# Full-word products in the local pass of a two-layer graph network, and the norms' clamp on VectorE

## The chip, the cores and the metric

The kernel runs on one core of a Trainium2 chip. The metric is the device time of one execution in microseconds; the number of a kernel is the median of its runs. The engines are PE (TensorE, matrix products), DVE (VectorE), ACT (ScalarE), POOL (GpSimd) and SP (the sync engine, which here only issues DMAs). Each engine works through its own list of instructions in order and waits at semaphores for the others.

## The reference, cut to what matters

There are 50000 nodes with 128 features and 25000 edges. The first layer is a graph convolution, a norm, four Runge-Kutta stages of a residual function with two convolutions each, and a last convolution; a second layer (attention) follows.

```
def _l2norm(x):
    return x / jnp.maximum(jnp.sqrt(jnp.sum(x * x, axis=-1, keepdims=True)), EPS)
def _gcn_conv(x, W, b, src, dst, dinv):
    h = x @ W
    agg = jax.ops.segment_sum(h[src] * norm[:, None], dst, ...)
    return agg + (dinv * dinv)[:, None] * h + b
x = _l2norm(_gcn_conv(node_embedding, W1, b1, ...))
def f(z):
    z1 = _l2norm(_gcn_conv(z, Wf1, bf1, ...))
    return _gcn_conv(z1, Wf2, bf2, ...) + z
k1 = f(x); k2 = f(x + 0.5 * k1); k3 = f(x + 0.5 * k2); k4 = f(x + k3)
x = x + (k1 + 2.0 * k2 + 2.0 * k3 + k4) / 6.0
return _gcn_conv(x, W2, b2, ...)          # then x + this, layer norm, attention layer
```

A node that no edge points to has only itself in each convolution, so its whole way through the first layer is ten products of its own row with a bias: W1, then Wf1 and Wf2 four times, then W2.

## The kernel before

The kernel has four parts one after the other: `prepare` (sorts the nodes into those that edges point to and the others), `local_pass`, `coupled_stages` (the nodes with edges, stage by stage) and `attention`. The change is in `local_pass` and in `split_weights` (line 687), which the local pass calls first to load the weights.

The local pass takes the nodes without incoming edges, in 200 tiles of 128 nodes, two tiles at a time ("a step"), four such pairs ("groups") side by side, so a block is 8 tiles and there are 25 blocks. A group passes through ten layers: "first" (W1), "mid" and "end" (Wf1 and Wf2) four times, "last" (W2). The steps of a block stand in a ring of 40 places q. Even places hold layers 0 to 4 of block b, odd places layers 5 to 9 of block b - 1, so that a group's next layer comes eight places later. Places 0 to 7 are "first" and "mid" (all with a norm), 8 to 31 alternate a "mid" with an "end", and 32 to 39 alternate "end" and "last". Steps that end in a norm are 20 of 40 (`normed`), and those that need a reciprocal root are 24 of 40 (`rooted`: the four of "last" end in a layer norm).

`staggered` (line 133) writes each engine's list: at turn t of the ring, each of its functions runs for place t minus its lag, in the order of the list it is given. What a step does, with its lag:

- PE: `turn` (0) transposes the pair (line 999, four 128x128 transposes), waiting for the layer before (eight places back); `multiply` (2) forms the product.
- ACT: `high` (0) copies the transposed pair out of the bank as fp32r, a reduced 32-bit type (line 1030); `scale` (6) multiplies by the reciprocal root (line 1053); `begin_rest` (1) starts the remainder; `square` (4) sums the squares (line 1063).
- DVE: `normalise` (6, "last" only, line 1077); `low` (1) subtracts the fp32r copy from the bank, giving the low part (line 1085); `add_rest` (3) adds what an "end" needs (one update at r = 1, 2, line 1097; three at r = 3, line 1104); `take` (3) adds bias or remainder to the product and empties the bank (lines 1130, 1135, 1147); `build` (0) makes part of a table for a later stage (lines 1159, 1166).
- POOL: `gather_x` (0) gathers the input of "first" (line 888, two indirect DMAs); `invert` (12): for a rooted step a clamp of the sums of squares (line 897; or the epsilon added to the variance, line 901) and the power -1/2 (line 905), then, in 36 of the 40 places, one DMA of `edge_tables`, a list of 786 small indirect DMAs that the coupled stages need (lines 652 to 680). The list of POOL and that of SP are written out in full; PE, ACT and DVE loop over two blocks.
- SP stores each layer's result and loads what the remainder needs.

A product of two 32-bit operands is made of three fp32r products:

```
for x, w in ((hi, w_hi), (hi, w_lo), (lo, w_hi)):
    for k in range(ks):
        last = nc.tensor.matmul(out, x(k), w[:, k, :], ...)
```

so a "mid" or "end" step has 12 matmuls of 128x256 (line 741), and an "end" also two with the bias row (line 744). The weights' high and low parts are made once by `split_weights` (lines 707 and 719). The coupled stages do the same product on whole 32-bit words with `full_product` (line 751).

## Time and profile before

| | us |
|---|---|
| time, median of 3 runs (7415.68 to 7420.93) | 7418.45 |
| span of the profiled execution | 7463.9 |
| PE busy | 6262.2 (84%) |
| VectorE busy | 6114.0 (82%) |
| ScalarE busy | 3838.3 (51%) |
| GpSimd busy | 4840.9 (65%) |

The profiled execution is one run under the profiler. A share of busy time is an average over all parts, and the parts have different limits. Register, branch, semaphore and DMA-issuing instructions are not counted as busy. A matmul's row shows a duration that overlaps the next one's; the distance from start to start is what it costs.

### The profile page before, as it was taken

What the parts mean: (1) busy time and instruction counts of PE and PEld (TensorE: products, weight loads), DVE (VectorE), ACT (ScalarE), POOL (GpSimd) and SP (SyncE); (2) the same over time, 40 slices, a digit from 0 to 9 for tenths busy, and PEclk for the clock granted to TensorE, in tenths of its full rate; (3) what the DMA queues carried; (4) which work ended last, traced back from release to release, by engine and by line L of the source; (5) the groups of instructions that cost most, each with busy time, mean ns of one, the idle gap of its engine ahead of it and who ended that gap; (6) DMA issues with size and microseconds to landing.
All of it is one profiled execution on the core that took longest, in us unless ns stands there. A gap on an engine that the chain in (4) does not pass through costs nothing. (4 is left out here: it accounts for less than half of the span.)

```text
span 7463.9 us, 156875 instructions
## 1 busy us (share of the span) xinstructions
PE 6262.2 (84%) x37260; PEld 5197.7 (70%) x37260; DVE 6114.0 (82%) x15796; ACT 3838.3 (51%) x10696; POOL 4840.9 (65%) x5469
## 2 busy tenths in 40 slices
PE   7699889899999657989989998999888765877776
PEld 3588888888889436867766676667666554865664
DVE  8588778787888777889879977997799887878887
ACT  6466666666666576733661166116622233654443
POOL 0488888888873576855776577657744565546665
PEclk8799999999999899999999999999999998988998
DMA  0365555554444466879779977997799765543432
GB/s 2 102 165 161 161 160 158 162 161 152 146 145 152 146 190 199 247 257 297 229 223 332 329 226 224 331 327 228 230 385 387 259 186 151 152 138 119 125 123 86
DMA packets 981268, 1483.74 MB, mean 199 GB/s; under 512 B 156967, under 2 KB 450705, under 8 KB 980647
## 3 DMA queue, kind: packets, MB, share of 16 engines
q1 hardware_dynamic: 685479, 922.39, 37.2%
q0 software_dynamic: 141504, 309.42, 16.2%
q10 hardware_dynamic: 153664, 244.12, 9.0%
q8 instruction: 333, 5.46, 0.3%
q14 instruction: 288, 2.36, 0.1%
HBM read 902.58 MB, written 573.11 MB: 198 GB/s over the span
## 5 line engine op out<-in xcount | busy, mean ns | idle before, releaser
L1336 PE MATMUL bank<-c_rows,sums_all 128*128 128x256 f32 (+1 forms) x3920 | 1320.9, 420 | 550.5 <-DVE c_rows L1487 304.3
L751 PE MATMUL bank<-wf_w,c_xt 128*128 128x256 f32 x6272 | 1615.0, 381 | 2.0 <-DVE y L1545 2.0
L1381 ACT ACTIVATE c_xt<-bank 128x512 f32<-128x512 f32 (+1 forms) x980 | 556.8, 568 | 1586.6 <-issue 831.0
L1307 POOL DMA_INDIRECT c_rows<-t_tab,src_pair x784 | 870.2, 1110 | 705.6 <-PE bank L1336 546.2
L1336 PEld LDWEIGHTS bank<-c_rows,sums_all 128*128 128x128 f32 x3920 | 633.9, 194 | 984.7 <-DVE c_rows L1487 478.7
L751 PEld LDWEIGHTS bank<-wf_w,c_xt 128*128 128x128 f32 x6272 | 1133.7, 191 | 127.0 <-ACT c_xt L1381 3.5
L1487 DVE SCALAR_TENSOR_TENSOR c_rows<-bank,carry,c_rows 32x256 f32<-32x256 f32 (+1 forms) x1950 | 913.7, 469 | 274.3 <-PE bank L1336 117.6
L1307 POOL DMA_INDIRECT c_rows<-z_tab,src_pair x784 | 770.7, 983 | 293.3 <-issue 189.5
L1085 DVE TENSOR_TENSOR lx_lo<-bank,lx_hi 128x512 fp32r<-128x512 f32 (+1 forms) x1000 | 658.6, 659 | 260.6 <-ACT lx_hi L1030 217.4
L1030 ACT ACTIVATE lx_hi<-bank 128x512 fp32r<-128x512 f32 (+1 forms) x1000 | 569.4, 572 | 580.4 <-PE bank L999 418.6
L741 PE MATMUL bank<-wf_hi,lx_hi 128*128 128x256 f32 x3200 | 725.0, 309 | 62.7 <-issue 49.4
L1501 DVE SCALAR_TENSOR_TENSOR c_u<-bank,lead,c_own 128x256 f32<-128x256 f32 x1764 | 758.5, 467 | 0.3
L1413 ACT ACTIVATE c_squares<-y,c_root_deg 128x256 f32<-128x256 f32 x980 | 490.2, 501 | 342.4 <-issue 223.5
L741 PE MATMUL bank<-wf_lo,lx_hi 128*128 128x256 f32 x3200 | 659.0, 288 | 0.0
L741 PE MATMUL bank<-wf_hi,lx_lo 128*128 128x256 f32 x3200 | 658.2, 288 | 0.0
L1347 PE MATMUL bank<-ident,c_u 128*128 128x128 f32 x3724 | 578.4, 277 | 0.3 <-DVE c_u L1501 0.3
L741 PEld LDWEIGHTS bank<-wf_hi,lx_hi 128*128 128x128 f32 x3200 | 505.7, 197 | 78.9 <-issue 64.3
L2038 POOL DMA_INDIRECT out_dram<-fl_y,node_of x396 | 394.4, 996 | 241.9 <-DVE fl_y L2356 145.9
L1315 POOL TENSOR_TENSOR c_inv<-c_ss,c_neg_half 128x2 f32<-128x2 f32 x588 | 422.1, 718 | 198.1 <-DVE c_ss L1570 86.1
L1347 PEld LDWEIGHTS bank<-ident,c_u 128*128 128x128 f32 x3724 | 475.4, 144 | 93.8 <-issue 4.5
L741 PEld LDWEIGHTS bank<-wf_lo,lx_hi 128*128 128x128 f32 x3200 | 512.2, 197 | 0.0
L741 PEld LDWEIGHTS bank<-wf_hi,lx_lo 128*128 128x128 f32 x3200 | 511.9, 197 | 0.0
(333 smaller groups left out, 14629.2 us busy)
## 6 DMA issues: line engine op xcount, KB each, us to landing
c_z<-z_tab SPq DMA_DIRECT2D x882, 256.0 KB
z_tab<-lz SPq DMA_DIRECT2D x400, 256.0 KB
t_tab<-lt SPq DMA_DIRECT2D x400, 256.0 KB
z_tab<-y ACTq DMA_DIRECT2D x392, 256.0 KB
c_own<-z_tab SPq DMA_DIRECT2D x392, 256.0 KB
t_tab<-y ACTq DMA_DIRECT2D x392, 256.0 KB
c_own<-t_tab SPq DMA_DIRECT2D x392, 256.0 KB
fl_x<-x_tab SPq DMA_DIRECT2D x396, 128.0 KB
```

What stands on the lines that cost most here:

```text
L741: last = nc.tensor.matmul(out, x(k), w[:, k, :], start=(n == 0), stop=(n == 3 * ks - 1 and not bias))
L751: last = nc.tensor.matmul(out, x(k), w[:, k, :], start=(k == 0), stop=(k == ks - 1 and not bias))
L1030: nc.scalar.activation(x_hi[:, k].rearrange("p k n -> p (k n)")[:, 0:n], psum[k][:, 0:n], ACT.Copy).then_inc(S["high"], 1)
L1085: v.tensor_tensor(x_lo[:, k].rearrange("p k n -> p (k n)")[:, 0:n], psum[k][:, 0:n], x_hi[:, k].rearrange("p k n -> p (k n)")[:, 0:n].bitc ...
L1307: pool.indirect_dma_start(out=rows[:, s, i, 0:win], out_offset=None, in_=source, in_offset=bass.IndirectOffsetOnAxis(ap=m["src_i"][:, t:t ...
L1315: nc.gpsimd.tensor_tensor(inv[:, s, :], ss[:, s, :], m["c_neg_half"][:], ALU.pow).then_inc(S["inverted"], 1)
L1336: nc.tensor.matmul(psum[s % 2][:, i * win:(i + 1) * win], sums[:, j * 2 + i, :], rows[:, s, i, 0:win], start=True, stop=True).then_inc(S[" ...
L1347: last = nc.tensor.transpose(psum[2 + s % 2][:, k * H2 + i * P:k * H2 + (i + 1) * P], u[:, s % 2, i, k * P:(k + 1) * P], ident[:])
L1381: nc.scalar.activation(xt[:, s % 2].rearrange("p k n -> p (k n)")[:, 0:n], psum[2 + s % 2][:, 0:n], ACT.Copy).then_inc(S["copied"], 1)
L1413: last = nc.scalar.activation(m["c_squares"][:, i, :], y[:, s, i, :], ACT.Square, scale=m["c_root_deg"][:, bass.ds(j * 2 + i, 1)], accum_o ...
L1487: v.scalar_tensor_tensor(rows[p0:p0 + 32, s, i, 0:win], before, m["carry"][p0:p0 + 32, bass.ds(j * 2 + i, 1)], rows[p0:p0 + 32, s, i, 0:wi ...
L1501: last = v.scalar_tensor_tensor(u[:, s % 2, i, 0:win], psum[s % 2][:, i * win:(i + 1) * win], m["lead"][:, bass.ds(j * 2 + i, 1)], u[:, s ...
```

## The change

The three fp32r products of the local pass become one product on whole 32-bit words: ScalarE's copy out of the bank (`high`, now `copy`) writes plain fp32, VectorE's `low` goes, PE's `multiply` calls `full_product` with the weights as loaded, and `split_weights` no longer splits them. The bias row of an "end" stays as two fp32r matmuls. The clamp (or the added epsilon) moves from POOL's `invert` to a new function `clamp` of VectorE with lag 5, placed behind `normalise` and ahead of `add_rest` and `take`; POOL keeps the power. The semaphore of the low part is gone: PE's transposes now wait for ScalarE's copy alone before they use a bank again.

```diff
@@ split_weights
             def _(act):
-                act.wait_ge(S["weights_in"], 64)
-                for n, (name, ks, width, _) in enumerate(parts):
-                    last = nc.scalar.activation(m[name + "_hi"][:, 0:ks, :], m[name + "_w"][:], ACT.Copy)
-                last.then_inc(S["w_hi"], 1)
                 act.wait_ge(S["biases_in"], 64)
...
-                for n, (name, ks, width, _) in enumerate(parts):
-                    nc.vector.tensor_tensor(m[name + "_lo"][:, 0:ks, :], m[name + "_w"][:],
-                                            m[name + "_hi"][:, 0:ks, :].bitcast(F32), ALU.subtract)
...
@@ local_pass
-        x_hi = sb("lx_hi", [P, 4, 2, H2], F32R)
-        x_lo = sb("lx_lo", [P, 4, 2, H2], F32R)
+        x_t = sb("lx_t", [P, 4, 2, H2])
...
                 def invert(b, q, odd):
                     h = odd * G + group[q]
-                    if normed[q]:
-                        pool.wait_ge(S["squared"], ph.at("squared", b, q))
-                        nc.gpsimd.tensor_scalar(ss[:, h, :], ss[:, h, :], L2_EPS ** 2, None, ALU.max
-                                                ).then_inc(S["clamped"], 1)
-                    elif rooted[q]:
-                        pool.wait_ge(S["chain"], ph.at("chain", b, q))
-                        nc.gpsimd.tensor_scalar(ss[:, h, :], mv[:, h, :, 1], LN_EPS, None, ALU.add
-                                                ).then_inc(S["clamped"], 1)
                     if rooted[q]:
                         pool.wait_ge(S["clamped"], ph.at("clamped", b, q))
...
                     for i in range(2):
-                        last = product(nc, psum[4 + n][:, i * width:(i + 1) * width],
-                                       lambda k: x_hi[:, n, k, i * P:(i + 1) * P],
-                                       lambda k: x_lo[:, n, k, i * P:(i + 1) * P],
-                                       m[w + "_hi"], m[w + "_lo"], ks,
-                                       (m["ones_r"], m["bf2_parts"]) if kind[c] == "end" else None)
+                        last = full_product(nc, psum[4 + n][:, i * width:(i + 1) * width],
+                                            lambda k: x_t[:, n, k, i * P:(i + 1) * P], m[w + "_w"], ks,
+                                            (m["ones_r"][:], m["bf2_parts"][:]) if kind[c] == "end" else None)
...
-                def low(b, q, odd):
-                    n = H2 if layer[q] == 0 else 2 * H2
-                    k = bank(b, q)
-                    dve.wait_ge(S["high"], ph.at("high", b, q))
-                    v.tensor_tensor(x_lo[:, k].rearrange("p k n -> p (k n)")[:, 0:n], psum[k][:, 0:n],
-                                    x_hi[:, k].rearrange("p k n -> p (k n)")[:, 0:n].bitcast(F32),
-                                    ALU.subtract).then_inc(S["low"], 1)
+                def clamp(b, q, odd):
+                    h = odd * G + group[q]
+                    if normed[q]:
+                        dve.wait_ge(S["squared"], ph.at("squared", b, q))
+                        v.tensor_scalar(ss[:, h, :], ss[:, h, :], L2_EPS ** 2, None, ALU.max
+                                        ).then_inc(S["clamped"], 1)
+                    elif rooted[q]:
+                        dve.wait_ge(S["chain"], ph.at("chain", b, q))
+                        v.tensor_scalar(ss[:, h, :], mv[:, h, :, 1], LN_EPS, None, ALU.add
+                                        ).then_inc(S["clamped"], 1)
...
-                staggered(dve, blocks, Q, early, [(6, normalise), (1, low), (3, add_rest), (3, take), (0, build)])
+                staggered(dve, blocks, Q, early, [(6, normalise), (5, clamp), (3, add_rest), (3, take), (0, build)])
```

The next rows show what stands in a row on three engines, from the program's order; they hold no times. GpSimd before, places 21 to 24 (`lss` the sums of squares, `linv` the reciprocal roots; the DMAs belong to the tables):

```order
L897 TENSOR_SCALAR lss<-lss 128x2
L905 TENSOR_TENSOR linv<-lss,lneg_half 128x2
L652 DMA own_three<-own_tab,own_key 128x2
L663 DMA pos_tab<-own_three 50688x2
L897 TENSOR_SCALAR lss<-lss 128x2
L905 TENSOR_TENSOR linv<-lss,lneg_half 128x2
L669 DMA lxo<-in_x,own_three 128x128
L897 TENSOR_SCALAR lss<-lss 128x2
L905 TENSOR_TENSOR linv<-lss,lneg_half 128x2
L652 DMA own_three<-own_tab,own_key 128x2
```

The same places after:

```order
L873 TENSOR_TENSOR linv<-lss,lneg_half 128x2
L649 DMA own_three<-own_tab,own_key 128x2
L660 DMA pos_tab<-own_three 50688x2
L873 TENSOR_TENSOR linv<-lss,lneg_half 128x2
L666 DMA lxo<-in_x,own_three 128x128
L873 TENSOR_TENSOR linv<-lss,lneg_half 128x2
L649 DMA own_three<-own_tab,own_key 128x2
```

The clamps are gone, and the powers and DMAs stand as they did. VectorE before, around a step with three updates of the remainder (`lxf` is that step's result, `lt` that of a step with a norm):

```order
L1085 TENSOR_TENSOR lx_lo<-bank,lx_hi 128x512
L1147 TENSOR_TENSOR lt<-bank,bf 128x512
L1084 REGISTER_ALU
L1085 TENSOR_TENSOR lx_lo<-bank,lx_hi 128x512
L1104 SCALAR_TENSOR_TENSOR lrest<-lz,lrest 128x512
L1103 REGISTER_ALU
L1104 SCALAR_TENSOR_TENSOR lrest<-lz,lrest 128x512
L1103 REGISTER_ALU
L1104 SCALAR_TENSOR_TENSOR lrest<-lz,lrest 128x512
L1120 REGISTER_ALU
L1128 REGISTER_ALU
L1130 SCALAR_TENSOR_TENSOR lxf<-bank,lrest 128x512
```

The same place after:

```order
L1050 TENSOR_SCALAR lss<-lss 128x2
L1072 SCALAR_TENSOR_TENSOR lrest<-lz,lrest 128x512
L1071 REGISTER_ALU
L1072 SCALAR_TENSOR_TENSOR lrest<-lz,lrest 128x512
L1071 REGISTER_ALU
L1072 SCALAR_TENSOR_TENSOR lrest<-lz,lrest 128x512
L1088 REGISTER_ALU
L1096 REGISTER_ALU
L1097 REGISTER_ALU
L1098 SCALAR_TENSOR_TENSOR lxf<-bank,lrest 128x512
L1049 REGISTER_ALU
L1050 TENSOR_SCALAR lss<-lss 128x2
```

The low parts are gone; a clamp stands ahead of the three updates, and the next one behind the take. PE before, one "end" step and the transposes ahead of it:

```order
L999 MATMUL bank<-ident,lt 128x128 x4
L741 MATMUL bank<-wf_hi,lx_hi 128x256 x2
L741 MATMUL bank<-wf_lo,lx_hi 128x256 x2
L741 MATMUL bank<-wf_hi,lx_lo 128x256 x2
L744 MATMUL bank<-bf_parts,ones_r 128x256
L741 MATMUL bank<-wf_hi,lx_hi 128x256 x2
L741 MATMUL bank<-wf_lo,lx_hi 128x256 x2
L741 MATMUL bank<-wf_hi,lx_lo 128x256 x2
L744 MATMUL bank<-bf_parts,ones_r 128x256
```

The same after:

```order
L967 MATMUL bank<-ident,lt 128x128 x4
L973 REGISTER_ALU
L728 MATMUL bank<-wf_w,lx_t 128x256 x2
L730 MATMUL bank<-bf_parts,ones_r 128x256
L728 MATMUL bank<-wf_w,lx_t 128x256 x2
L730 MATMUL bank<-bf_parts,ones_r 128x256
```

Four full-word matmuls stand where twelve were; the two bias rows stay.

## Rows read from the trace of the kernel before

**Rows 1.** L676 (table DMAs), L905 (power): min/median/max ns, first, last start.

```profile
L676 POOL DMA_INDIRECT src_pair<-pos_tab,src_i x196: 943/1071/1487, 1741.6 to 2221.3; - x196
L905 POOL TENSOR_TENSOR linv<-lss,lneg_half x600: 708/722/1260, 260.0 to 2483.2; 128x2 f32<-128x2 f32 x150
```

**Rows 2.** Stretches: length; busy us of PE, PEld, DVE, ACT, POOL; clock; DMA.

```profile
1570.00:1659.00 89.00, 80.59 (x638) 78.11 (x637) 70.14 (x139) 57.42 (x167) 72.27 (x93) 0.94 0.52 162
1573.00:1585.00 12.00, 12.00 (x101) 11.53 (x100) 8.72 (x15) 12.00 (x42) 8.65 (x16) 1.00 0.48 158
1617.00:1656.00 39.00, 31.47 (x224) 29.60 (x222) 29.67 (x68) 14.56 (x37) 32.00 (x37) 0.87 0.50 152
2280.00:2361.00 81.00, 76.90 (x643) 74.88 (x642) 70.73 (x140) 57.49 (x170) 32.88 (x57) 1.00 0.45 158
```

**Rows 3.** GpSimd in order of time, stretch II: start, us, instruction.

```profile
1589.34 0.73 POOL L905 TENSOR_TENSOR linv<-lss,lneg_half 128x2 f32<-128x2 f32 x1
1590.26 1.10 POOL L663 DMA_INDIRECT pos_tab<-own_three  x1 [0.20 <-issue]
...
1592.69 0.24 POOL L897 TENSOR_SCALAR lss<-lss 128x2 f32<-128x2 f32 x1
1593.02 1.17 POOL L905 TENSOR_TENSOR linv<-lss,lneg_half 128x2 f32<-128x2 f32 x1
```

**Rows 4.** GpSimd's clamps in stretch I, of the same view.

```profile
1578.81 0.21 POOL L897 TENSOR_SCALAR lss<-lss 128x2 f32<-128x2 f32 x1 [0.83 <-ACT lsquares L1063]
...
1582.97 0.21 POOL L897 TENSOR_SCALAR lss<-lss 128x2 f32<-128x2 f32 x1 [0.82 <-ACT lsquares L1063]
```

**Rows 5.** PE's transposes in order of time, one for each step, stretch II.

```profile
1503.88 0.60 PE L999 MATMUL bank<-ident,lt 128*128 128x128 f32 x4
...
1505.99 0.60 PE L999 MATMUL bank<-ident,lz 128*128 128x128 f32 x4
...
1507.87 0.60 PE L999 MATMUL bank<-ident,lt 128*128 128x128 f32 x4
```

**Rows 6.** GpSimd's power of one ring place, nine blocks apart.

```profile
813.93 1.19 POOL L905 TENSOR_TENSOR linv<-lss,lneg_half 128x2 f32<-128x2 f32 x1
...
1616.77 1.19 POOL L905 TENSOR_TENSOR linv<-lss,lneg_half 128x2 f32<-128x2 f32 x1
```

**Rows 7.** PE in the coupled stage, in order of time.

```profile
4004.97 1.03 PE L751 MATMUL bank<-wf_w,c_xt 128*128 128x256 f32 x4
4005.83 0.48 PE L1336 MATMUL bank<-c_rows,sums_all 128*128 128x256 f32 x1
```

**Rows 8.** The page's groups: mean ns behind the comma, then idle time.

```profile
L1381 ACT ACTIVATE c_xt<-bank 128x512 f32<-128x512 f32 (+1 forms) x980 | 556.8, 568 | 1586.6 <-issue 831.0
...
L1085 DVE TENSOR_TENSOR lx_lo<-bank,lx_hi 128x512 fp32r<-128x512 f32 (+1 forms) x1000 | 658.6, 659 | 260.6 <-ACT lx_hi L1030 217.4
L1030 ACT ACTIVATE lx_hi<-bank 128x512 fp32r<-128x512 f32 (+1 forms) x1000 | 569.4, 572 | 580.4 <-PE bank L999 418.6
```

**Rows 9.** Clamp on DVE and power on POOL in the last coupled stage.

```profile
6002.76 0.17 DVE L1570 TENSOR_SCALAR c_ss<-c_mv 128x2 f32<-128x2 f32 x1
...
6003.02 0.71 POOL L1315 TENSOR_TENSOR c_inv<-c_ss,c_neg_half 128x2 f32<-128x2 f32 x1 [0.76 <-DVE c_ss L1570]
```

**Rows 10.** VectorE in order of time, steps with three updates.

```profile
1616.69 2.18 DVE L1104 SCALAR_TENSOR_TENSOR lrest<-lz,lrest 128x512 f32<-128x512 f32 x3
1618.91 0.69 DVE L1130 SCALAR_TENSOR_TENSOR lxf<-bank,lrest 128x512 f32<-128x512 f32 x1
```

**Rows 11.** ScalarE's groups in one block, 1570 to 1659 us.

```profile
L1053 ACT ACTIVATE lt<-lt,linv 128x256 f32<-128x256 f32 x32 | 14.5, 502 | 8.5 <-POOL linv L905 8.3
L1063 ACT ACTIVATE lsquares<-lt 128x256 f32<-128x256 f32 x32 | 12.9, 407 | 0.0
```

**Rows 12.** VectorE at the start of the local pass.

```profile
244.00 1.29 DVE L719 TENSOR_TENSOR wf_lo<-wf_w,wf_hi 128x512 fp32r<-128x512 f32 x2
```

**Rows 13.** Line L1166, a VectorE tensor-scalar, as in group 1.

```profile
L1166 DVE TENSOR_SCALAR lbuilt<-lrows_i,dst_f x196: 256/279/504, 254.2 to 2371.4; 128x128 f32<-128x128 f32 x196
```

More of the change, by code:

```diff
@@ L266, in gnn_kernel @@
         early("dst_f", [P, TE])
-        for name, ks, width in (("w1", 1, H2), ("wf1", 2, H2), ("wf2", 2, H2), ("w2", 2, D)):
-            early(name + "_hi", [P, ks, width], F32R)
-            early(name + "_lo", [P, ks, width], F32R)
         early("ones_r", [P, P], F32R)
@@ L714, in _ @@
                 dve.wait_ge(S["weights_in"], 64)
-                dve.wait_ge(S["w_hi"], 1)
                 dve.wait_ge(S["biases_in"], 64)
                 nc.vector.tensor_scalar(not_one[:], m["ident"][:, 1:2], -1.0, 1.0, ALU.mult, ALU.add)
-                for n, (name, ks, width, _) in enumerate(parts):
-                    nc.vector.tensor_tensor(m[name + "_lo"][:, 0:ks, :], m[name + "_w"][:],
-                                            m[name + "_hi"][:, 0:ks, :].bitcast(F32), ALU.subtract)
                 nc.vector.tensor_scalar(m["ones_r"][:], m["ident"][:], 0.0, 1.0, ALU.mult, ALU.add)
@@ L733, in _ @@
                                                b_rest[:], ALU.mult, ALU.add)
-def product(nc, out, hi, lo, w_hi, w_lo, ks, bias=None):
-    n, last = 0, None
-    for x, w in ((hi, w_hi), (hi, w_lo), (lo, w_hi)):
-        for k in range(ks):
-            last = nc.tensor.matmul(out, x(k), w[:, k, :], start=(n == 0), stop=(n == 3 * ks - 1 and not bias))
-            n += 1
-    if bias:
-        last = nc.tensor.matmul(out, bias[0][:], bias[1][:], start=False, stop=True)
-    return last
 def full_product(nc, out, x, w, ks, bias=None):
@@ L818, in local_pass @@
         rates = {
-            "turned": one, "high": one, "low": one, "product": one, "taken": one,
+            "turned": one, "copied": one, "product": one, "taken": one,
             "rest_set": [[0, 0, 0, 0, 1, 0, 1, 0, 3, 1][layer[q]] for q in range(Q)],
@@ L994, in turn @@
                     if prev:
-                        pe.wait_ge(S["low"], ph.at("low", *prev))
+                        pe.wait_ge(S["copied"], ph.at("copied", *prev))
                     src = x_in if c == 0 else source[c]
@@ L1004, in multiply @@
                     c, n = layer[q], bank(b, q)
-                    pe.wait_ge(S["high"], ph.at("high", b, q))
-                    pe.wait_ge(S["low"], ph.at("low", b, q))
+                    pe.wait_ge(S["copied"], ph.at("copied", b, q))
                     prev = ph.back(b, q, 4)
@@ L1022, in _, with copy @@
             def _(act):
-                def high(b, q, odd):
+                def copy(b, q, odd):
                     n = H2 if layer[q] == 0 else 2 * H2
@@ L1029, in high @@
                         act.wait_ge(S["product"], ph.at("product", *prev))
-                    nc.scalar.activation(x_hi[:, k].rearrange("p k n -> p (k n)")[:, 0:n], psum[k][:, 0:n],
-                                         ACT.Copy).then_inc(S["high"], 1)
+                    nc.scalar.activation(x_t[:, k].rearrange("p k n -> p (k n)")[:, 0:n], psum[k][:, 0:n],
+                                         ACT.Copy).then_inc(S["copied"], 1)
                 def begin_rest(b, q, odd):
@@ L1065, in square @@
                     last.then_inc(S["squared"], 1)
-                staggered(act, blocks, Q, early, [(0, high), (6, scale), (1, begin_rest), (4, square)])
+                staggered(act, blocks, Q, early, [(0, copy), (6, scale), (1, begin_rest), (4, square)])
             @block.vector
```

## The prediction

> **What bounds the kernel now.** I read the busy times by stretch first, then what each engine waits for in those stretches, then single instructions. The change touches only the local pass, which runs from about 250 us to 2483 us [rows 1], so the whole question is what sets its pace. It works through a ring of 40 steps per block. The page's busy line names PE first, and a block looks PE-bound too: 80.6 of 89 us [rows 2]. The other engines say more. GpSimd is busy 72.3 us of the same block by its instructions alone, and every indirect DMA on it is followed or preceded by 0.2 to 0.3 us of issue that is not counted as busy [rows 3]. Three stretches of one block, each with another limit:
>
> - Stretch I, about 18 us, the eight steps in which every step has a norm. ScalarE has hardly a gap (PE's row there is pipelined matmuls); GpSimd is idle before its clamps, waiting for the squares, and the clamps come 4.16 us apart for two steps [rows 2, 4]. ScalarE is the bound.
> - Stretch II, about 31 us, 16 steps with one norm in every two. PE takes 2.11 us for a step with the bias row (1503.88 to 1505.99) and 1.88 us without [rows 5], 4.0 us for two steps. GpSimd takes 3.68 us for the same two steps: power to power from 1589.34 to 1593.02 [rows 3], and a little more where a power takes 1.17 us instead of 0.72. Both are near the bound.
> - Stretch III, about 40 us, 16 steps in which the eight gathers of the next block are issued as well. GpSimd is full: 32.0 us busy of 39, 37 instructions, the rest is issue time, while PE is busy only 31.5 us [rows 2]. GpSimd is the bound, and PE waits for what it delivers.
>
> Block to block it is 89.2 us: (1616.77 - 813.93) / 9 [rows 6]. GpSimd's queue of table DMAs lasts until 2221 us; the power runs on until 2483 us [rows 1]. So there are (2221 - 260) / 89.2 = 22.0 block lengths with tables, of which the first block, half filled, is counted apart: 21.3. After them come (2483 - 2221) / 81 = 3.2 blocks without tables.
>
> **The change part by part.**
>
> *Products.* A step with two k-tiles falls from 12 reduced-precision matmuls to four full-word ones. The same full-word shape runs in the coupled stage: four of 128x256 and the next matmul start 0.86 us apart (4004.97 to 4005.83) [rows 7], 0.215 us each. A step without the bias row, now 1.88 us, of which four transposes are about 0.35, becomes 0.35 + 0.86 to 0.95 = 1.25; with the bias rows about 1.5 to 1.6. Two steps: 2.8 instead of 4.0 us. This is the large removal, 0.6 us on each of 1000 steps, but it is on the path only where PE sets the end: nowhere in I and III, and in II only down to GpSimd's pace.
>
> A rule speaks against this edit. The rows give 0.215 us for a full-word matmul [rows 7]. The Trainium skill (FP8 and Floating Point Precision, TensorE Precision Notes) counts four passes through the array for true FP32, which for 256 columns would be twice the row's time, an estimate from that page; the sum by it is a rival below. The trace disagrees with the page here.
>
> *Removed on VectorE: the low parts.* 1000 subtractions of 0.659 us [rows 8], 26 us of each block. VectorE stood at 71 us of 81 where tables no longer run [rows 2]. Off the path in I and III; it helps the tail.
>
> *ScalarE's copy* writes plain words instead of the reduced type: 0.568 against 0.572 us for the same shape [rows 8]. Nothing.
>
> *Clamp moved from GpSimd to VectorE.* On GpSimd clamp start to power start is 0.33 us (1592.69 to 1593.02) [rows 3], 24 times a block. VectorE does the same operation on the same shape in the coupled stage in 0.17 us, and the power starts 0.26 us after the clamp's start [rows 9]. Where GpSimd is the bound, it saves 0.33 us each: 8 in stretch II, 7 in III, and 1 at the start of I (the other 8 lie in I, where the squares come late anyway and 0.26 replaces 0.33). 16 x 0.33 = 5.3 us a block. Nothing else leaves GpSimd's queue, so its sum is the new limit of II: 31 - 8 x 0.33 = 28.3 us, above PE's 8 x 2.8 = 22.4.
>
> *What the move queues.* The clamp issues no DMA, so no queue but these two engines changes. It waits in VectorE's order behind the take of one step later, and everything on VectorE waits behind it for the squares. The power waits for the clamp, and the table DMAs wait behind the power. The place to look is where the odd steps need three updates of the remainder: 2.18 us, then a take of 0.69 [rows 10]. There the clamp comes about 1.2 us later than its squares (2.9 us of VectorE work against 1.9 us of ScalarE between two squares, plus the clamp), and GpSimd, with a DMA between the two powers, is free 0.9 us before it. That is one such place and a smaller one after it (two steps of VectorE make 0.17 + 0.69 + 2.18 + 0.69 = 3.7 us against GpSimd's 3.35 plus stalls); after that the gathers keep GpSimd behind again. In the last steps VectorE's round (two normalisations, an update, a take, a clamp) is some 3.2 to 3.6 us against 3.35. I take 0.7 us a block; the bounds are 0 (GpSimd always behind) and 11 (rival below).
>
> Tables: 21.3 x (5.3 - 0.7) = 98 us.
>
> *Tail.* Without table DMAs the block takes 81 us with PE at 76.9 and VectorE at 70.7 [rows 2]. Afterwards PE has about 52, VectorE 70.7 - 26 + 24 x 0.17 = 49, ScalarE 57.5 as before. So the block lies between 57.5 and 81. Between them stands the loop over two steps: two scalings, 0.45 each, two squares, 0.40 each [rows 11], the remainder's start on ScalarE 0.6, clamp to power 0.26, power 0.72: 3.3 to 3.4 us against 4.0. Twelve such pairs save 7 us; VectorE's relief in the last steps I put at 2. 3.2 x 9 = 29 us, bounds 0 and 3.2 x 20 = 64.
>
> *Start.* The splitting of the weights: on ScalarE it is over before the biases arrive and costs nothing; on VectorE the two larger subtractions take 1.29 us [rows 12] and the two smaller some 0.3 each, 1.9 us, on the path to the first gather. The first, half-filled block waits for its own chain, which loses the low part and half the product's time, 1.3 us on each of five layers: 6 us. Together 8.
>
> **Sum.** 98 + 29 + 8 = 135 us. The profiled execution has a span of 7463.9 us, 0.6% above the median of the runs; I take the difference off the median: 7418 - 135 = **7283 us**.
>
> **The rivals.**
>
> *PE is the bound after all.* Then 1000 steps lose 0.6 us each and the pass runs down to GpSimd's bare busy time, 72.3 - 24 x 0.3 = 65 us a block: 24 x 21.3 = 510 us, about 6900. For it: the page's PE row and 2.0 us steps in II. Against it: 32.0 of 39 us plus issue on GpSimd in III [rows 2], where PE waits.
>
> *VectorE's clamp has to wait for GpSimd's running instruction.* Then it starts only when the DMA before the power ends, and GpSimd idles 0.26 us for it instead of working 0.33: nothing left of the 98 but some 0.07 x 16 x 21.3 = 24, less the holds of 15. The tail and start remain: 7418 - 37 - 9 = 7372. For it: now and then a VectorE tensor-scalar of one input takes 0.504 instead of 0.279 us [rows 13], so something does stand in its way. Against it: the median is 0.279. The Trainium skill (SBUF — State Buffer, Who interferes with whom) says that such an instruction in a two-port mode and GpSimd exclude each other, whoever comes second waiting for the whole of the other; the trace agrees at most for few of them.
>
> *Four passes.* A full-word matmul takes twice 0.215 here: two steps cost PE 2 x 0.35 + 8 x 0.43 + 0.25 = 4.4 us. Stretch II becomes 8 x 4.4 = 35 us, 4 more than now, against 2 saved elsewhere: 21.3 x 2 + 3.2 x 4 - 8 = +47, 7465. Against it: [rows 7].
>
> *Slower by VectorE's order.* If each of the four powers in the steps with three updates waits for a full round of updates and take, 2.18 + 0.69 = 2.9 us, GpSimd loses 11.5 us a block and gains 5.3: 21.3 x 6.2 = 132 us lost, less 37: 7513. It decides at 5.3 us of holds a block. For it: VectorE is in order and its waits for the squares now stand in that order. Against it: two of the four come where GpSimd is 4 us behind because of the gathers, and VectorE loses 26 us of work a block.
>
> **How the numbers follow.** Forecast 0.66; clamp behind GpSimd 0.12; PE the bound 0.04; four passes 0.03; slower by VectorE's order 0.07; holds that just eat the gain, with a short tail gain, 0.08. 0.2% is 15 us, about what a measurement of this kernel can tell from no change. Faster: 0.66 + 0.12 + 0.04 + 0.03 of the last = 0.85; same 0.05; slower 0.10. The range: downwards all 24 clamps off the path and a long tail, 21.3 x 7.9 + 64 x 0.7 + 10 = 223, so 7195; upwards the clamp rival, 7385. The four-pass and VectorE rivals and the 6900 stay outside.
>
> **What would show it.** Right: GpSimd's pair in II at 3.3 to 3.5 us with next to no idle time, a block of 84 to 85 us while tables run, PE's steps at 1.3 to 1.6 us with gaps that end on ScalarE, the last table DMA near 2120 us, blocks near 72 us after it, stretch I unchanged at 4.16 us for two steps. Wrong: powers that wait for the clamp by more than 0.3 us in most steps (then look at what stands before the clamp on VectorE), full-word matmuls more than 0.25 us apart, or a granted clock well under the 0.87 to 1.00 of now [rows 2], since PE will have gaps.

## The result and the profile after

The changed kernel takes 7438.34 us (median of 7 runs, 7431.24 to 7440.64), the kernel before 7420.13 us beside it: a ratio of 1.0024 with an interval of 1.0013 to 1.0035. It is a little slower, by 18 us, where 135 us less had been forecast; the time lies outside the range of 7195 to 7385. The profiled execution of the changed kernel has a span of 7438.7 us, so here the trace and the median agree. That of the kernel before (7463.9 us) does not: behind the last power of the local pass it takes 4980.7 us, while the profiles of all the other kernels take 4937 to 4947 us there, in parts that the change does not touch. The two profiles are therefore compared up to the last power only.

The local pass holds the loss. Its last power starts at 2497.8 us instead of 2483.2 [rows 1], and the last table DMA at 2234 instead of 2221 us. I cut its blocks where the prediction cut them, at the starts of GpSimd's powers: stretch I from the power of place 39 to that of the next place 8, stretch II from place 8 to 24, stretch III from 24 to 39. Of one block of each kernel (columns: start and end, length, then busy time of PE, PE's weight loads, VectorE, ScalarE and GpSimd with the number of their instructions, PE's granted clock as a share of full speed, DMA share, GB/s), first the kernel before:

```profile
1300.20:1318.98 18.78, 18.23 (x152) 17.88 (x153) 14.88 (x30) 17.40 (x60) 13.88 (x23) 1.00 0.47 153
1318.98:1350.15 31.17, 31.17 (x268) 31.00 (x266) 25.96 (x44) 25.67 (x72) 25.66 (x33) 1.00 0.62 178
1350.15:1389.51 39.36, 29.12 (x230) 27.80 (x229) 31.65 (x73) 14.82 (x37) 32.29 (x37) 0.96 0.51 151
```

and the same block of the changed kernel:

```profile
1303.36:1320.83 17.47, 16.34 (x91) 13.97 (x91) 8.87 (x25) 16.87 (x60) 11.95 (x14) 1.00 0.49 161
1320.83:1356.17 35.34, 35.34 (x203) 31.74 (x202) 16.31 (x35) 25.21 (x71) 22.23 (x24) 1.00 0.57 157
1356.17:1392.69 36.52, 32.40 (x192) 28.92 (x191) 25.63 (x67) 15.55 (x41) 28.94 (x31) 0.95 0.56 163
```

Stretches I and III became shorter, and stretch II, in which PE is busy from end to end in both kernels, became 4.2 us longer. Over all blocks with tables the means are 18.4, 31.2 and 39.4 us before and 17.5, 35.3 and 37.0 after; a block went from 89.0 to 89.8 us. 21.3 blocks of +0.84 make 18 us, three blocks without tables 4 (80.9 to 82.2 us each), and the start gave 7 back (the second block's first power comes at 317.4 instead of 324.4 us): 15 of the 18 us measured.

Why PE needs longer stands in its rows of the changed kernel, in order of time, at the same place as [rows 5] (start, duration, engine, line, operation, how many records in a row):

```profile
1502.26 0.60 PE L967 MATMUL bank<-ident,lt 128*128 128x128 f32 x4
1502.70 1.03 PE L728 MATMUL bank<-wf_w,lx_t 128*128 128x256 f32 x4
1503.38 0.47 PE L730 MATMUL bank<-bf_parts,ones_r 128*128 128x256 f32 x1
1503.68 1.02 PE L728 MATMUL bank<-wf_w,lx_t 128*128 128x256 f32 x4
1504.36 0.47 PE L730 MATMUL bank<-bf_parts,ones_r 128*128 128x256 f32 x1
1504.66 0.60 PE L967 MATMUL bank<-ident,lt 128*128 128x128 f32 x4
1505.10 1.89 PE L728 MATMUL bank<-wf_w,lx_t 128*128 128x256 f32 x8
1506.83 0.60 PE L967 MATMUL bank<-ident,lz 128*128 128x128 f32 x4
```

The step at 1505.10 issues four matmuls: two halves of the nodes, two k-tiles each. The trace has eight records for them, and from 1505.10 to 1506.83 they take 1.73 us. A full-word matmul of this shape is two records, 0.215 us apart, and costs 0.43 us. A step with the bias row, which starts with its transposes at 1502.26 and ends at 1504.66, takes 2.40 us instead of 2.11, one without (1504.66 to 1506.83) 2.17 instead of 1.88 [rows 5]. The page of the changed kernel says the same by its counts:

```profile
L728 PE MATMUL bank<-wf_w,lx_t 128*128 128x256 f32 x6400 | 1571.4, 381 | 2.9 <-DVE lx L1103 2.9
```

800 steps with 256 columns and two k-tiles issue 3200 such matmuls, and there are 6400 records.

The clamp did in the main what was expected of it. GpSimd's power follows the end of the squares by 0.29 us where GpSimd is free, against 0.38 before, and it waits for VectorE's clamp mostly because the squares are late. That shows in the waits of the changed kernel from 600 to 2200 us (sum in us, how often, the longest), where the clamp's wait for the squares is larger than the power's wait for the clamp:

```profile
DVE lss L1050 <- ACT lsquares L1028: 407.4, 300, 2.5
POOL linv L873 <- DVE lss L1050: 262.6, 234, 2.3
```

### The profile page after: what moved, and what is told of

It is laid out like the page before. It is cut to its first block and busy times, and to the rows that moved or that the text cites. A ratio compares the mean times of both kernels' runs of the same rounds, so it can differ in the third digit from the quotient of the medians.

```text
span 7438.7 us, 147933 instructions
## 1 busy us (share of the span) xinstructions
PE 6358.2 (85%) x33460; PEld 5105.8 (69%) x33460; DVE 5598.3 (75%) x15392; ACT 3832.3 (52%) x10692; POOL 4628.3 (62%) x4869
## 3 DMA queue, kind: packets, MB, share of 16 engines
q1 hardware_dynamic: 685479, 922.39, 37.7%
## 5 line engine op out<-in xcount | busy, mean ns | idle before, releaser
L728 PE MATMUL bank<-wf_w,lx_t 128*128 128x256 f32 x6400 | 1571.4, 381 | 2.9 <-DVE lx L1103 2.9
L728 PEld LDWEIGHTS bank<-wf_w,lx_t 128*128 128x128 f32 x6400 | 1130.0, 191 | 120.0 <-ACT lx_t L995 2.3
L995 ACT ACTIVATE lx_t<-bank 128x512 f32<-128x512 f32 (+1 forms) x1000 | 570.2, 570 | 620.4 <-PE bank L967 613.1
L873 POOL TENSOR_TENSOR linv<-lss,lneg_half 128x2 f32<-128x2 f32 x600 | 469.9, 784 | 537.8 <-DVE lss L1050 481.7
L1050 DVE TENSOR_SCALAR lss<-lss 128x2 f32<-128x2 f32 x500 | 96.6, 193 | 591.7 <-ACT lsquares L1028 591.7
L1371 ACT ACTIVATE y<-y,c_inv 128x256 f32<-128x256 f32 x980 | 440.9, 498 | 2.3 <-POOL c_inv L1283 2.1
L1018 ACT ACTIVATE lt<-lt,linv 128x256 f32<-128x256 f32 x800 | 359.9, 500 | 74.8 <-POOL linv L873 74.6
L730 PE MATMUL bank<-bf_parts,ones_r 128*128 128x256 f32 x800 | 376.8, 471 | 0.0
```

The lines of the kernel that those rows point to most:

```text
L728: last = nc.tensor.matmul(out, x(k), w[:, k, :], start=(k == 0), stop=(k == ks - 1 and not bias))
L873: nc.gpsimd.tensor_tensor(inv[:, h, :], ss[:, h, :], neg_half[:], ALU.pow).then_inc(S["inverted"], 1)
L995: nc.scalar.activation(x_t[:, k].rearrange("p k n -> p (k n)")[:, 0:n], psum[k][:, 0:n], ACT.Copy).then_inc(S["copied"], 1)
L1371: last = nc.scalar.activation(y[:, s, i, :], y[:, s, i, :], ACT.Copy, scale=inv[:, s, i:i + 1])
```

## The experiments

Theory: the full-word product sets PE's pace in stretch II and takes back what the clamp's move gives in I and III. Rival: the clamp's place in VectorE's order. The first three kernels take the change apart. "Before" was timed beside each group, at 7419 to 7423 us.

**The clamp alone.** The kernel before, with the clamp moved to VectorE:

```
-  staggered(dve, blocks, Q, early, [(6, normalise), (1, low), (3, add_rest), (3, take), (0, build)])
+  staggered(dve, blocks, Q, early, [(6, normalise), (5, clamp), (1, low), (3, add_rest), (3, take), (0, build)])
```

> The kernel before with one half of the change: the clamp on VectorE, ahead of the low part in its order; the products stay in three reduced-precision parts. Theory 1 (the full-word product on PE is what cost the time): the middle steps stay at PE's 4.0 us for two, so stretch II stays near 31 us; stretch III falls from 39.5 to about 37 and stretch I from 18.2 to about 17.5, as they did in the changed kernel: 3 us a block over 21 blocks, 7420 - 63 - 5 = about 7350 (7335 to 7375). Theory 2 (the clamp's place in VectorE's order holds the powers back, all the more with 26 us of low parts a block in that order): the same or slower than before, 7420 to 7480, with GpSimd idle before its powers in stretch II.

Measured: 7440.91 us, 1.0026 of before (1.0017 to 1.0035). A miss for the theory as I had put it: the half that was to gain loses as much as the whole change. Its mean block is 89.2 us: I 17.4, II 32.6, III 39.2 on average. Stretch II is a loss at once, though GpSimd has less to do there: PE was already the bound (before, its 24 steps of places 8 to 31 follow each other in 48.4 us, where their own prices of 2.11 and 1.88 us make 47.9), and now its steps at places 28 and 30 take 2.6 and 2.7 us instead of 1.87, since low parts stand behind the clamp. Stretch III falls into two kinds of block, taken up below.

**The words alone.** The changed kernel with the clamp back on GpSimd:

```
-  staggered(dve, blocks, Q, early, [(6, normalise), (5, clamp), (3, add_rest), (3, take), (0, build)])
+  staggered(dve, blocks, Q, early, [(6, normalise), (3, add_rest), (3, take), (0, build)])
```

> The changed kernel with the clamp back on GpSimd: the other half of the change, full-word products alone. Theory 1: stretch II stays at about 35.3 us, since PE sets it; stretches I and III go back to 18.2 and 39.5 us; 93 us a block against 89.0 before, 21 x 4 = +85 less some 5 at the start: about 7500 (7470 to 7530), slower than the changed kernel by 60. Theory 2 (the clamp's place): faster than the changed kernel, at or below 7400, with stretch II near 31 us or shorter.

Measured: 7496.58 us, 1.0098 (1.0082 to 1.0113), as the theory had it to 4 us. Its mean block is 92.6 us: I 18.0, II 34.7, III 39.9. Beside the full-word products the clamp's move is worth 58 us; beside the three-part products it cost 18. The two halves of the change are not to be added up.

**Half of the product.** The changed kernel, with the second k-tile of each two-tile product left out, so that its two middle steps cost PE what the prediction had taken for the whole product:

```
-  lambda k: x_t[:, n, k, i * P:(i + 1) * P], m[w + "_w"], ks,
+  lambda k: x_t[:, n, k, i * P:(i + 1) * P], m[w + "_w"], 1,
```

> The changed kernel with the second k-tile of every two-tile product left out, so half of PE's product work in the local pass is missing; everything else, the clamp's place too, is unchanged. It makes two middle steps cost PE what the prediction took for the whole product, about 2.8 us. Theory 1: GpSimd bounds stretch II, which falls from 35.3 to 28 to 29.5 us; the whole comes to the predicted 7283 or so (7240 to 7330). Theory 2: the time stays within 20 us of 7438, since VectorE's order is what it was.

Measured: 7203.5 us, 0.9706 (0.9693 to 0.9719): 235 us less than the changed kernel, more than the theory had said. One block:

```profile
1198.19:1215.68 17.49, 13.17 (x72) 9.74 (x71) 8.88 (x25) 16.88 (x60) 11.97 (x14) 1.00 0.49 160
1215.68:1242.70 27.02, 24.41 (x147) 20.37 (x146) 15.82 (x35) 25.27 (x73) 22.72 (x25) 1.00 0.76 206
1242.70:1278.57 35.87, 24.32 (x126) 20.74 (x127) 25.27 (x67) 14.70 (x39) 29.07 (x31) 0.86 0.58 165
```

Stretch II is 27.0 us, and PE is no longer busy to its end. GpSimd now goes from power to power without waiting: 3.27 us with two table DMAs between (1230.45 to 1233.72; 3.68 in [rows 3] with the clamp), 4.51 with three (1225.94 to 1230.45):

```profile
1225.94 0.72 POOL L873 TENSOR_TENSOR linv<-lss,lneg_half 128x2 f32<-128x2 f32 x1
1226.86 1.01 POOL L666 DMA_INDIRECT lxo<-in_x,own_three  x1 [0.20 <-issue]
1228.17 0.94 POOL L649 DMA_INDIRECT own_three<-own_tab,own_key  x1 [0.30 <-issue]
1229.42 1.00 POOL L660 DMA_INDIRECT pos_tab<-own_three  x1 [0.30 <-issue]
1230.45 0.72 POOL L873 TENSOR_TENSOR linv<-lss,lneg_half 128x2 f32<-128x2 f32 x1
1231.36 1.02 POOL L666 DMA_INDIRECT lxo<-in_x,own_three  x1 [0.19 <-issue]
1232.68 0.95 POOL L649 DMA_INDIRECT own_three<-own_tab,own_key  x1 [0.30 <-issue]
1233.72 0.76 POOL L873 TENSOR_TENSOR linv<-lss,lneg_half 128x2 f32<-128x2 f32 x1
```

**What the clamp's move is worth with PE out of the way.** The same kernel with one k-tile, the clamp back on GpSimd as in the words alone:

> The kernel with one k-tile per product (second k-tile left out, as in the run that gave 7203), but with the clamp back on GpSimd. PE is out of the way in both, so the difference is the clamp's move alone. The prediction's term for it, 16 x 0.33 - 0.7 = 4.6 us a block over 21.3 blocks plus some 10 at the end and the start, gives 7203 + 108 = about 7310 (7290 to 7340), with stretch II at about 29.5 to 30 instead of 27.0 us and stretch III at 39 instead of 36.2. Rival: VectorE's waits take back what GpSimd saves, so that the two differ by under 40 us.

Measured: 7340.62 us, 0.9894 (0.9878 to 0.9909), 137 us above the run with VectorE's clamp. The same block:

```profile
1272.57:1290.54 17.97, 13.89 (x70) 10.49 (x68) 8.93 (x17) 16.36 (x56) 13.96 (x24) 0.91 0.45 148
1290.54:1320.88 30.34, 25.11 (x150) 20.84 (x150) 16.94 (x27) 25.55 (x73) 25.50 (x32) 1.00 0.67 183
1320.88:1359.70 38.82, 24.99 (x126) 21.19 (x125) 22.30 (x57) 15.09 (x41) 31.74 (x38) 0.82 0.54 158
```

On the mean the block is 87.3 instead of 80.8 us: 6.5 us for 24 clamps, 3.3 of them in stretch II, 2.7 in III, 0.5 in I. The prediction's 4.6 us a block was too low, not too high: the time lies at the upper end of what was expected.

**The middle clamps of the changed kernel.** Those of places 8 to 23 on GpSimd, the others on VectorE:

```
+  if 8 <= q < 24:
+      pool.wait_ge(S["squared"], ph.at("squared", b, q))
+      nc.gpsimd.tensor_scalar(ss[:, h, :], ss[:, h, :], L2_EPS ** 2, None, ALU.max).then_inc(S["clamped_own"], 1)
+      pool.wait_ge(S["clamped_own"], ph.at("clamped_own", b, q))
```

> The changed kernel with the clamps of places 8 to 23 (stretch II) back on GpSimd; those of stretches I and III stay on VectorE. If PE's full-word products set stretch II, its eight clamps are worth nothing wherever they are: II stays at 35.3 us and the time within 12 us of 7438. If VectorE's waits for the squares hold up the takes there and that lengthens II, it falls below 34 us and the time below 7410. If the clamps still count 0.33 us each there, as the prediction had it, the time grows by 21 x 8 x 0.33 = 55 us to about 7490.

Measured: 7438.04 us, 1.0024 (1.0015 to 1.0033), the time of the changed kernel to 0.3 us. The length of the stretch was a miss: it is 34.0 us, but I is 18.0 and III 37.8, and the sum of the three is the same 89.8 us. The powers at the two borders only moved; PE's 24 steps of places 8 to 31 take 54.8 us in both kernels. So eight clamps and what hangs on their order are worth nothing where PE has no gap.

**Why the clamp alone cost time.** Two kernels with three-part products move the clamp in VectorE's order: behind the low part,

```
+  [(6, normalise), (1, low), (5, clamp), (3, add_rest), (3, take), (0, build)]
```

> Three-part products as before, clamp on VectorE, but behind the low part in its order instead of ahead of it. With the clamp ahead of the low part (the run before this one) PE's steps at places 28 and 30 grew from 1.87 to 2.6 and 2.7 us and stretch III was 39.2 us on average. Theory A (the clamp's wait for the squares holds up the low part, and the product behind it): stretch II back to 31.2 us, stretch III at 37 to 37.5, I at 17.5, 86 us a block: 7420 - 21 x 3 - 5 = about 7350 (7335 to 7375). Theory B (VectorE has no room for 24 more instructions and waits a block beside 26 us of low parts, wherever they stand): 7420 to 7450, within 15 us of the run with the clamp ahead.

and behind the take as well.

```
+  [(6, normalise), (1, low), (3, add_rest), (3, take), (5, clamp), (0, build)]
```

> Three-part products as before, clamp on VectorE behind both the low part and the take. Theory A (what stands behind the clamp's wait is what is held): nothing that PE needs is behind it; stretch II 31.2 us; the powers come up to a take (0.69 us) later, which stretch III shows only where GpSimd is not behind: 7340 to 7385. Theory B: 7420 to 7450 as with the clamp ahead of the low part.

Measured: 7436.94 us, 1.0025 (1.0016 to 1.0034), and 7462.56 us, 1.0054 (1.0040 to 1.0068). Theory A has fallen as the whole reason: stretch II does come down to 31.7 us in both (PE's step at place 28 is back at 1.95 and 1.87 us; that at place 30 is still 2.73 us in the first and 1.87 in the second), but stretch III grows to 40.4 and 40.6 us on the mean. Sorted by odd and even blocks its length shows what is behind it (medians from power 33 to power 39, us):

| kernel | next block odd | next block even |
|---|---|---|
| before | 13.7 | 14.0 |
| changed kernel | 12.4 | 13.4 |
| clamp alone | 13.4 | 17.8 |
| clamp behind the low part | 14.0 | 18.3 |
| clamp behind the take | 15.2 | 20.0 |

VectorE's loop body covers two blocks, and its end lies between place 39 of an odd block and place 0 of the even one after it. There VectorE stands still for 2 to 3 us without waiting for anything that the profile shows, and in these three kernels, at 23 of their 27 ends of the body, a second time soon after. From the waits of VectorE, 600 to 2200 us, in the kernel with the clamp behind the low part (nine ends of the loop body lie in it):

```profile
DVE lx_lo L1088 <- issue: 22.4, 9, 2.7
DVE lrest L1111 <- issue: 22.2, 9, 2.9
```

and one such place in order of time, VectorE and then GpSimd:

```profile
1280.38 0.69 DVE L1133 SCALAR_TENSOR_TENSOR lz<-bank,lrest 128x512 f32<-128x512 f32 x1
1283.71 0.69 DVE L1088 TENSOR_TENSOR lx_lo<-bank,lx_hi 128x512 fp32r<-128x512 f32 x1 [2.64 <-issue]
1284.32 0.16 DVE L1081 TENSOR_SCALAR lss<-lmv 128x2 f32<-128x2 f32 x1
1286.76 0.49 DVE L1111 TENSOR_TENSOR lrest<-lx_add,b 128x256 f32<-128x256 f32 x1 [2.28 <-issue]
```

```profile
1284.57 0.72 POOL L897 TENSOR_TENSOR linv<-lss,lneg_half 128x2 f32<-128x2 f32 x1 [0.82 <-DVE lss L1081]
1285.48 1.01 POOL L669 DMA_INDIRECT lxo<-in_x,own_three  x1 [0.20 <-issue]
1286.80 0.95 POOL L652 DMA_INDIRECT own_three<-own_tab,own_key  x1 [0.30 <-issue]
1291.93 0.81 POOL L897 TENSOR_TENSOR linv<-lss,lneg_half 128x2 f32<-128x2 f32 x1 [4.18 <-DVE lss L1081]
```

Before, GpSimd clamped the last layer's variance itself from values that were ready, and had DMAs to go on with; now its power waits for an instruction that stands behind VectorE's hole, 4.18 us here, and the DMAs behind the power wait too. The hole is in the changed kernel as well, at the same place and nine times, but once instead of twice:

```profile
DVE lss L1054 <- issue: 22.6, 9, 2.7
```

The kernel before has it too, 2.3 to 3.3 us ahead of a low part at nine places 176 to 180 us apart, and there it costs stretch III 0.3 us. That the hole comes from the loop is read from its place and its period, and from the first blocks, which the program writes out ahead of the loop: at the ends of blocks 1 and 3 (counted from 0), ahead of an even block but without a jump back, the stretch of the table lasts 13.3 and 13.5, 13.9 and 14.1, 15.2 and 15.3 us in the three kernels, as ahead of an odd block. The trace also shows what goes on during a hole: in 17 of the 18 of the kernel with the clamp behind the low part a packet of the instruction queue q14 starts in the hole's first 1.3 us, and in the other one just ahead of it, though there is only one such packet in 11 us. That queue from 600 to 2200 us (packets, MB, share of the DMA engines), then in the two holes above:

```profile
q14 instruction: 143, 1.17, 0.3%
q14 instruction: 1, 0.01, 0.7%
q14 instruction: 1, 0.01, 0.8%
```

So the hole is likely time in which instructions are loaded after the jump; no run took the loop away to show it.

**Which clamps.** Three-part products; VectorE clamps only at places 0 to 7 and 33 to 39, GpSimd at 8 to 31 (the same lines as for the middle clamps, with 32 for 24, on the kernel with the clamp behind the low part):

> Three-part products throughout; VectorE clamps only at places 0 to 7 and 33 to 39, behind the low part; the clamps of places 8 to 31 stay on GpSimd. In the run with all clamps behind the low part the powers at places 24 to 30 waited 1.9 to 4.0 us behind three updates of the remainder and a low part, and PE's steps at 12 and 30 grew. If that is what made it slower than before, it is gone here: I 17.5, II 31.2, III 38 to 38.5, about 87 us a block, 7420 - 21 x 2 - 5 = about 7375 (7360 to 7395). If it is the low part of the gathered layer that stands ahead of the clamp and ties GpSimd's queue to its own gathers (places 33 to 39), stretch III stays at 39.5 to 40.5 us and the time at 7415 to 7440.

Measured: 7427.53 us, 1.0014 (1.0004 to 1.0023). The second reading's time: stretches I and II are as both had them (17.8 and 31.4 us), stretch III is 40.2 us, 39.4 or 41.3 by the parity of the block. The holds at places 24 to 30 were a small part of the loss; the end of stretch III, where VectorE's clamps, low parts and normalisations and GpSimd's powers wait for each other in turn, is the larger one. How much of it is the hole and how much the low part was not settled.

**A mixture.** The last layer has products of 128 columns. Where nothing holds it up, PE's step with it takes 1.33 us in the changed kernel and 1.73 before, so there the full word is the cheaper form. Three-part products elsewhere, the clamp behind the low part:

```
+  if kind[c] == "last":
+      last = full_product(nc, psum[4 + n][:, i * width:(i + 1) * width],
+                          lambda k: x_t[:, q // 2 % 2, k, i * P:(i + 1) * P], m["w2_w"], ks)
```

> A mixture: three-part products for the first, mid and end layers; the last layer (128 columns) with full words and without its low part, since PE's steps with it took 1.33 us in the changed kernel and 1.73 before; clamp on VectorE behind the low part. If PE's price by shape is what decides, stretch II stays at 31.2 us as before, stretches I and III come to 17.5 and 36.9 as in the changed kernel, 85.6 us a block, and the blocks without tables to 77: 7420 - 21 x 3.4 - 3 x 4 - 5 = about 7330 (7310 to 7360). If VectorE's order decides, it stays at 7400 or above.

Measured: 7398.56 us, 0.9974 (0.9964 to 0.9983). It beats both kernels, but by less than expected (about 7330), and the time is close to the 7400 of the other reading, that VectorE's order decides: I 17.5, II 31.7, III 38.8. Then the first layer in full words too, so that no low part waits for gathered rows:

```
+  if kind[c] in ("first", "last"):
+      x = x_f[:, q // 2 % 2:q // 2 % 2 + 1, :] if c == 0 else x_t[:, q // 2 % 2]
```

> The mixture that gave 7399, with the first layer in full words too, so that no low part waits for gathered rows; all clamps on VectorE behind the low part. If the low part of the gathered layer ties GpSimd to its own gathers, stretch III falls from 38.8 to about 37.3 us: 7399 - 21 x 1.5 = about 7367 (7350 to 7385). If the clamps held at places 24 to 30 are all of it, within 10 us of 7399.

Measured: 7374.8 us, 0.9941 (0.9928 to 0.9955): III 37.7 us, much as the first reading had it (37.3). And the same with the clamps of places 8 to 31 on GpSimd:

> As the run with the first and the last layer in full words, but the clamps of places 8 to 31 on GpSimd, so that nothing of VectorE's holds the powers where three updates stand. Both causes are taken away: I 17.5, II 31.2, III about 37 to 38, 86 us a block and 77 without tables: 7420 - 21 x 3 - 12 - 5 = about 7340 (7320 to 7370). If clamps on VectorE at places 24 to 30 earned more (0.33 us each on GpSimd) than their waits cost, it is slower than the run with all on VectorE.

Measured: 7388.29 us, 0.9957 (0.9944 to 0.9971), a miss: slower than with all on VectorE. Over places 8 to 31 the clamps earn more on VectorE than their waits cost: with them on GpSimd III is 38.7 instead of 37.7 us and I 0.3 longer, though II is 0.4 us shorter. Last, the three updates of the remainder spread over two turns of VectorE:

```
-  [(6, normalise), (1, low), (5, clamp), (3, add_rest), (3, take), (0, build)]
+  [(6, normalise), (1, low), (5, clamp), (3, add_rest), (3, take), (2, add_two), (0, build)]
```

> The mixture with the first and last layer in full words and all clamps on VectorE (7375), with the three updates of the remainder at the odd places 25 to 31 spread over two turns of VectorE: two at the end of the turn ahead, the third where it was. The work is the same; the longest row of VectorE between a clamp and the one before shrinks from low, three updates and take (3.6 us) to low, update and take (2.0 us). If what held the clamps and low parts at places 24 to 31 was that row, PE's step at place 30 falls from 2.7 to about 2.1 us, the powers at 24 to 30 wait less for their clamps, and the kernel gains 0.5 to 1 us a block: 7350 to 7367. If not, within 5 us of 7375.

Measured: 7350.67 us, 0.9905 (0.9888 to 0.9921), the fastest that computes the whole reference. PE's step at place 30 falls from 2.73 to 1.87 us, and in one block the powers at places 24 and 26 wait 0.85 and 0.62 us behind their squares instead of 1.94 and 1.86; so the row of updates was what held them. Its stretch II is 30.7 us on the mean, below the 31.2 of before, III 38.0, a block 86.2 us:

```profile
1261.98:1279.54 17.56, 17.21 (x137) 16.55 (x136) 13.10 (x32) 16.64 (x58) 11.98 (x15) 0.99 0.47 155
1279.54:1310.10 30.56, 30.56 (x264) 30.56 (x263) 25.72 (x51) 24.75 (x72) 22.75 (x25) 1.00 0.67 166
1310.10:1347.64 37.54, 29.71 (x226) 28.03 (x224) 30.06 (x76) 15.80 (x42) 29.52 (x30) 0.95 0.62 174
```

## Why the prediction was wrong

**The products: the step that failed.** The prediction took 0.215 us for a full-word matmul from four rows that start 0.86 us before the next line [rows 7]. That is the price of a record, not of a matmul: four rows were two matmuls, one half of the nodes. Two steps cost PE 2.17 + 2.40 = 4.57 us instead of the 2.8 of the sum. What could have shown it stands on the page of before: the coupled stages go over 98 pairs of tiles in eight layers with two k-tiles, four such matmuls each, 98 x 8 x 4 = 3136, and the page counts twice as many.

```profile
L751 PE MATMUL bank<-wf_w,c_xt 128*128 128x256 f32 x6272 | 1615.0, 381 | 2.0 <-DVE y L1545 2.0
```

The rival of four passes priced the step nearly right (4.4 us for two, stretch II at 35 us) and had a chance of 0.03, because the rows seemed to speak against it. The prediction's own sign, full-word matmuls more than 0.25 us apart, counted records too: they are 0.215 us apart here as well. By the four passes that the Trainium skill (FP8 and Floating Point Precision, TensorE Precision Notes) counts for true FP32, 256 columns make 4 x 256 / 2.4 GHz = 427 ns, an estimate from that page (the granted clock is 1.00 in this stretch, the upper level); the trace has 0.43 us, and agrees, where the prediction said that it did not. The rival's total of 7465 was 27 us too high: it put the gain in the other stretches at 2 us a block, and it was 3.3; and it put the loss of the blocks without tables at 13 us, and it was 4.

**What bounds the kernel: half right.** Stretches I and III were read rightly. Of stretch II the prediction said that both engines were near the bound. It was PE that set it: its steps there follow each other at their own price, and the run with one k-tile and GpSimd's own clamps puts GpSimd's pace at 30.3 us, against the 31.2 of before. So GpSimd was near, as the prediction said, but nothing taken from it could shorten the stretch by more than PE allowed. Had the products cost what was assumed, the rest would have followed as forecast, and a little more: the run with half the product has stretch II at 27.0 us (forecast 28.3), a block of 80.8 (84 to 85), blocks without tables at 69 on the mean (72), and 7203.5 in all.

**The clamp's move: right in kind, too small in size.** 16 x 0.33 - 0.7 = 4.6 us a block was forecast; it was 6.5 us where PE has room, 137 us in all. In the changed kernel only stretches I and III could take it, 3.3 us a block together with the missing low parts. The hold at the three updates came as forecast: the power at place 24 waits 1.15 us there (forecast about 1.2). The rival by which VectorE's clamp has to wait for GpSimd's running instruction came true for some of the clamps, and cost little. In the changed kernel 246 of the 600 clamps start while one of GpSimd's indirect DMAs runs. Of these, 91 that start 0.52 to 0.73 us into it take 0.26 to 0.44 us and end within 0.04 us of its end; the other 155 take 0.15 to 0.17 us, as all but one of those do that start beside no DMA. One short clamp, and one long one with the DMA that it ends with:

```profile
1318.23 0.17 DVE L1050 TENSOR_SCALAR lss<-lss 128x2 f32<-128x2 f32 x1 [1.20 <-ACT lsquares L1028]
1319.73 1.05 POOL L660 DMA_INDIRECT pos_tab<-own_three  x1 [0.19 <-issue]
1320.31 0.43 DVE L1050 TENSOR_SCALAR lss<-lss 128x2 f32<-128x2 f32 x1 [0.31 <-ACT lsquares L1028]
```

So the loss is at most 0.27 us for about one clamp in seven, and the clamp's move was not reduced to nothing, as the rival had it.

**What the prediction did not see** is that the two parts of the change need each other. It judged the clamp's wait in an order from which the low parts had already gone, and there it was right; on its own the same move costs 18 us.

**The tail, the start and the clock.** 29 us were forecast for the blocks without tables; they lost 4, since PE sets them as well (it is busy for 82.0 of 82.0 us there, 2253 to 2335 us). The start gave 7 us, forecast 8. The granted clock, named as a danger, stayed as it was: 1.00, 1.00 and 0.95 in the three stretches, 1.00, 1.00 and 0.96 before.

## What to carry to other kernels

Before a duration is taken from a row, compare the number of its records with the number of instructions that the program issues: a price read per record was off by a factor of two here, and nothing else in the sum mattered as much. An engine whose steps follow each other through a stretch at their own price is its bound, however near another one is, and what is saved elsewhere in that stretch is lost. PE's busy time alone does not tell: it fills 12.00 of 12.00 us of stretch I as well [rows 2], where ScalarE set the pace. A step that is moved to another engine puts whoever waits for it behind everything in that engine's order, the stops at its loop's end among them, so its worth depends on what else stands in that order.

## What the runs showed of the hardware

A 32-bit matmul of 128x256 stands in the trace as two records and costs 0.43 us; one of the reduced-precision type is one record and 0.12 us, as in a step with the bias row of the kernel with the clamp alone (two k-tiles to a row of L741, one bias matmul to a row of L744):

```profile
1161.16 0.40 PE L741 MATMUL bank<-wf_hi,lx_lo 128*128 128x256 f32 x2
1161.40 0.28 PE L744 MATMUL bank<-bf_parts,ones_r 128*128 128x256 f32 x1
1161.52 0.40 PE L741 MATMUL bank<-wf_hi,lx_hi 128*128 128x256 f32 x2
```

So three reduced matmuls (0.36 us) cost less than one full word. With 128 columns it is the other way round: the last layer's step takes PE 1.33 us with four full-word matmuls and 1.73 with twelve reduced ones, where nothing holds it up. VectorE, which runs a loop, stands still for 2 to 3 us at the end of the body, with a packet of an instruction queue in nearly every such stop; that cost stretch III 0.3 us a jump in the kernel before, and 4.3 to 4.8 us in the three kernels in which GpSimd waits for VectorE's clamps beside the low parts. And a clamp of 128x2 on VectorE that starts late in one of GpSimd's indirect DMAs lasts until that DMA instruction ends, 0.26 to 0.44 instead of 0.17 us.
